# Two attentions with heads: where the normalised rows of one batch are turned, and which engine scales those of the last batch

### What is the reference?

```python
def _layernorm(x, axis=-1, eps=1e-05):
    m = jnp.mean(x, axis=axis, keepdims=True)
    v = jnp.var(x, axis=axis, keepdims=True)
    return (x - m) / jnp.sqrt(v + eps)
...
x = x + jnp.tanh(g_xattn[0]) * _L0_xattn_ref(_layernorm(x), ctx_1024, ctx_1024, ...)
x = x + jnp.tanh(g_ffn[0]) * _L0_ffn_ref(_layernorm(x), ...)
x = x + jnp.tanh(g_xattn[1]) * _L1_xattn_ref(ctx_1024, ctx_1024, _layernorm(x), ...)
x = x + jnp.tanh(g_ffn[1]) * _L1_ffn_ref(_layernorm(x), ...)
...
```

### What does the change do?

LNT moves from unit 32 to unit 33 in the first attention's table. GpSimd's call of `normal` looks three units ahead there instead of two, so that it stays at unit 30. `normal` returns behind the power for the last batch, and VectorE's program gets the two scalings of that batch at its end, with the waits that GpSimd had. This last part is in both attentions.

```diff
--- before.py
+++ after.py
@@ -523,7 +523,7 @@
                       "TOK0": 22, "TOK1": 22, "BACK": 24, "WO": 26, "LNT": 32}
             else:
                 AT = {"K0": -6, "K1": -5, "Q0": -4, "Q1": -3, "NMT": 9, "V": 12, "AV0": 16, "AV1": 20,
-                      "TOK0": 22, "TOK1": 23, "BACK": 25, "WO": 27, "LNT": 32}
+                      "TOK0": 22, "TOK1": 23, "BACK": 25, "WO": 27, "LNT": 33}
             LAST = (NBATCH - 1) * UNITS + AT["LNT"]
             units = range(AT["K0"], LAST + 1)
 
@@ -627,6 +627,8 @@
 
                         pool.wait_ge(link, 6 * (b + 1))
                         pool.tensor_tensor(sm[:, 7, 0:2], sm[:, 6, 0:2], mhalf[:, 0:2], ALU.pow).then_inc(rstd, 1)
+                        if b == NBATCH - 1:
+                            return
                         pool.wait_ge(rstd, b + 1)
                         if b:
                             pool.wait_ge(a_full, a_no["LNT", b - 1] + 1)
@@ -646,7 +648,7 @@
                             if b == 0:
                                 pool.wait_ge(scaled, 1)
                             out_bias(b)
-                        b = due("LNT", unit + 2)
+                        b = due("LNT", unit + (3 if causal_l else 2))
                         if b is not None:
                             normal(b)
                         if causal_l:
@@ -841,6 +843,12 @@
                         b = due("WO", unit - 1)
                         if b is not None:
                             moments(b)
+                    last = NBATCH - 1
+                    dve.wait_ge(rstd, last + 1)
+                    dve.wait_ge(a_full, a_no["LNT", last - 1] + 1)
+                    for t in range(2):
+                        ins = dve.tensor_scalar(xs[:, t, :], x_of(last)(t), sm[:, 4, t:t + 1], sm[:, 7, t:t + 1], ALU.subtract, ALU.mult)
+                    ins.then_inc(xs_in, 1)
 
                 @block.tensor
                 def _(pe):
```

### What does the profiler show before the change?

One profiled execution on the slowest core, in us unless ns is written; L12 is line 12 of the kernel. 1 busy time (PEld: TensorE's weight loads), 2 busy tenths in 40 slices (PEclk: granted clock), 3 DMA queues, 4 the chain that ended last, 5 costly groups with the idle time before them and its releaser, 6 DMA issues. The chain is left out here.

```text
span 1566.8 us, 29003 instructions
## 1 busy us (share of the span) xinstructions
PE 1389.0 (89%) x9586; PEld 1121.1 (72%) x9587; DVE 685.2 (44%) x2234; ACT 660.4 (42%) x1482; POOL 505.8 (32%) x563
## 2 busy tenths in 40 slices
PE   5999987999999999889997999976677999868798
PEld 3566765789999997657775889964455777746687
DVE  4666734400000004457762500015852654437885
ACT  3255543144444442236654344434343444325452
POOL 4355541022222221032322022215407734322530
PEclk9799998999999999979998999986879999989899
DMA  8500005456665654000001846640034876110000
GB/s 284 166 2 1 2 1 179 157 169 200 194 210 191 204 195 129 0 14 15 15 15 48 265 145 193 213 139 1 0 133 160 264 244 212 44 54 1 1 27 27
DMA packets 114273, 176.92 MB, mean 113 GB/s; under 512 B 20571, under 2 KB 90861, under 8 KB 113529
## 3 DMA queue, kind: packets, MB, share of 16 engines
q1 hardware_dynamic: 103999, 147.40, 29.9%
q0 software_dynamic: 10176, 28.24, 5.1%
HBM read 136.21 MB, written 39.35 MB: 112 GB/s over the span
## 5 line engine op out<-in xcount | busy, mean ns | idle before, releaser
L1442 ACT ACTIVATE kT<-ps,b_sb 128x128 f32<-128x128 f32 x312 | 114.7, 368 | 155.7 <-PE ps L1557 134.7
L718 ACT ACTIVATE wbuf<-ps 128x512 f32<-128x512 f32 (+1 forms) x256 | 123.6, 542 | 84.8 <-PE ps L963 84.3
L1557 PEld LDWEIGHTS ps<-qT,wbuf 128*128 128x128 f32 x1248 | 145.4, 192 | 3.9 <-issue 1.9
L1557 PE MATMUL ps<-qT,wbuf 128*128 128x128 f32 x1248 | 145.7, 275 | 1.7 <-issue 1.7
L1567 PE MATMUL ps<-L0f_second,kT 128*128 x624 | 141.1, 379 | 0.0
L277 POOL TENSOR_TENSOR sm<-sm,mhalf 128x4 f32<-128x4 f32 (+1 forms) x40 | 42.8, 1069 | 266.7 <-DVE sm L272 266.7
L1567 PEld LDWEIGHTS ps<-L0f_second,kT 128*128 128x128 f32 x624 | 115.5, 190 | 14.1
L963 PE MATMUL ps<-nmT_r,sel_r 32*128 32x256 f32 (+1 forms) x512 | 110.1, 426 | 0.0
L765 DVE CUSTOM_DVE_ANT_0 ps<-ps,ts 128x128 f32<-128x128 f32 (+1 forms) x256 | 83.2, 391 | 46.2 <-PE ps L939 46.2
L768 DVE TENSOR_REDUCE nmax<-ps 128x2 f32<-128x512 f32 x128 | 80.5, 684 | 31.8 <-PE ps L939 31.7
L1968 ACT ACTIVATE kT<-ps,b_sb 128x128 f32<-128x128 f32 x152 | 55.6, 368 | 72.8 <-PE ps L2055 62.8
(11 more groups left out here) (458 smaller groups left out, 3152.0 us busy)
## 6 DMA issues: line engine op xcount, KB each, us to landing
wbuf<-in_L_w SPq DMA_DIRECT2D x66, 1024.0 KB, 5.1
tree_rows<-rt SPq DMA_DIRECT2D x3, 3151.0 KB, 23.1
prob<-tree_rows SPq DMA_DIRECT2D x69, 137.0 KB
tree_outputs<-probT SPq DMA_DIRECT2D x69, 128.0 KB
L0f_second<-in_L_w SPq DMA_DIRECT2D x8, 1024.0 KB, 11.8
ts<-in_L_b SPq DMA_DIRECT2D x58, 128.0 KB, 2.9
wbuf<-in_L_rec SPq DMA_DIRECT2D x3, 2048.0 KB, 9.0
expert_rows<-vbuf SPq DMA_DIRECT2D x2, 2048.0 KB, 10.5
```

The costliest lines, as they stand in the source:

```text
L718: act.activation(PT[:, k, :, q0:], ps[:, a_bank("ST", b, k), :].rearrange("p (h s) -> p h s", h=2)[:, :, q0:], ACT.Exp, scale=scale).then_ ...
L1442: act.activation(hs[:, f, :], hidden(f), func, bias=b1_sb[:, v, f:f + 1]).then_inc(h_in, 1)
L1557: ins = pe.matmul(hidden(f), first[v][:, kk, f * P:(f + 1) * P], xgT[:, kk, :], start=(kk == 0), stop=(kk == KD - 1))
```

### How long did it take before?

| what | value |
|---|---|
| median of 3 runs | 1569.21 us (1568.17 to 1570.72) |
| the profiled execution, its own time | 1568.48 us |
| its span in the trace | 1566.8 us |
| TensorE matmul busy | 1389.0 us (89% of the span) |
| TensorE weight load busy | 1121.1 us (72%) |
| VectorE busy | 685.2 us (44%) |
| ScalarE busy | 660.4 us (42%) |
| GpSimd busy | 505.8 us (32%) |
| mean granted TensorE clock | 0.945 of full speed |

### What was predicted before the run?

TensorE was taken as the bound, its waits lying in the two attentions' drains. -0.2 - 2.66 - 0.6 - 3.55 + 0.4 = -6.6 us from 1568.48 gave 1561.9, plus 0.73 to the runs' median: 1562.6, range 1560.0 to 1566.0.

### Faster or slower?

The edit saved 0.65% of the run time.

| | time, us | against before |
|---|---|---|
| before, median of 3 | 1569.21 (1568.17 to 1570.72) | |
| changed, median of 3 | 1558.72 (1558.25 to 1561.77) | 0.9935 [0.9916, 0.9955] |
| the same kernel again (`both_again`), median of 7 | 1559.97 (1555.93 to 1564.01) | 0.9937 [0.9915, 0.9958] |

Single runs also spread more than the three of before had shown: in the second comparison the kernel before ran 30 times, from 1562.69 to 1575.71 us.

What follows compares the result with a forecast made beforehand.

Steps and rivals of the forecast that it cites:

- What bounds it: TensorE, busy 89% of the span; its remaining waits stand nearly all in the last 25 us of each attention.
- The rival in which the whole gain of the first drain is taken back: Experts' phase: a load or gather ends at a time earlier work sets, only 1.8 us arrive, 1567.4; chance 0.08.
- The steady part: First attention before its drain: TensorE busy 19.98 of 20 us, so moving LNT there gains nothing by coming earlier.
- the maxima: Batch 7's transposed scores wait 0.21 us for ScalarE's copy of the maxima; LNT now lies between: -0.2, booked once.
- LNT(5): First attention's drain: LNT(5) runs in idle time behind BACK(6), so WO(6) comes 0.58 us earlier.
- LNT(6): First attention's drain: BACK(7) goes ahead of LNT(6); WO(7) starts 2.66 us earlier, including the 0.58 of WO(6).
- WO(7)'s clock: First attention's drain: WO(7), 3.75 us at low clock, gets half the step to the second attention's 2.44: -0.6.
- the first rival: Larger gain by the clock: WO(7) in 1.96 us (-1.2), short low stretches behind the barriers (-1.1), 1560.3; chance 0.13.
- VectorE's scaling: End of both drains: batch 7's two scalings in 0.73 us, power to LNT(7) 0.90 us; -1.77 and -1.78, together -3.55.
- The clock behind the barriers: Routing matmuls after each attention start at half clock, 4.8 and about 3.4 us; +0.4, ends -0.7 and +1.4.
- The range: 1560.0 to 1566.0 us: from the larger-gain rival up to 1564.4 plus 1.5 for the spread of three runs.
- the rival of the PSUM banks: TensorE stands for bank evictions in six LNTs of the first attention, 1.96 us each: 1574.4, slower; chance 0.03.

Runs made afterwards that it cites:

- move_only: The changed kernel without VectorE's scaling: LNT one unit later in the first attention, GpSimd still scales every batch; 0.9974 against the kernel before, 4.1 us less.

### Why was the prediction wrong?

- **What bounds it** held for the drains: most of the gain lies in them, on TensorE's own path, and their lead passed the barrier whole (9.23 us at LNT(7) of batch 7 and at the next phase's first matmul). It did not hold for the steady part, of which the prediction said that "nothing that merely comes earlier there is worth anything", and 1.6 us of the lead were lost later in the phase of experts. The rival in which the whole gain of the first drain is taken back did not come true, but a smaller loss of that kind is there, and its larger part is unexplained.
- **The steady part** was mis-sized: "the same four transposes at another place in a full TensorE program", booked at -0.2 with the maxima. It was 1.01 us, from the starts of WO. A busy TensorE hid three things in its busy time: the step between unlike matmuls, a wait under another matmul, and the new stand for a bank, which takes 0.33 us back. The wait of the earlier trace rows, for which the -0.2 was booked, did go; the interval it lies in gained 0.10.
- **LNT(5)**: 0.58 us forecast; WO(5) to WO(6) went from 16.08 to 15.50. Right.
- **LNT(6)**: 2.08 us forecast at the lower clock (2.66 less 0.58), 2.06 measured there (`move_only`). At full clock, which was the commoner case (five traces of six), 2.49.
- **WO(7)'s clock** is the step that failed most: "I take half of the step to it: -0.6". In all four traces of the changed kernel WO(7) took 1.89 us, against 3.65 in the mean of the old order: -1.8, and -1.86 in the kernel's own two traces. Over all six traces of the new order the mean is 2.18, about -1.5. Even the whole step to 2.44 would have been short, and that row was one draw of a time that lies anywhere from 1.89 to 3.58. "Over 1 us of idle time between BACK(7) and LNT(6)" did not lose the clock in five traces of six. I had named this as the first rival at 0.13. Its first half, the fast WO(7), was the commoner case; its second half, short low stretches behind the barriers, was not seen. The Trainium skill ("TensorE: Matmul & The Clock Gate", Part 1) says that the number of matmuls run slow at a start varies between runs of one kernel. The first projections agree, at 3.67 or 5.37 us in the same code; the 1.89 and 3.62 us of WO(7) in one and the same order show the like in the middle of a kernel.
- **VectorE's scaling** was right: 0.91 us for 0.90, 0.73 for the pair, 0.41 for one. The estimate from the Trainium skill ("VectorE: DVE Perf Modes", "The perf-mode tier table"), 0.29 us for one, did not come true; the trace's price did.
- **The clock behind the barriers**, +0.4, was sized too low, and this hid gain: it was low for about 5.7 and 5.4 us in the changed trace (4.8 and 3.4 before), a loss of some 0.5 and 1.0 us at half of the difference, just past my end of +1.4. The other three traces of the changed kernel have 5.4 to 5.7 and 5.3 to 5.4 us, those of the old order 2.8 to 4.8 (unfilled) and 3.0 to 5.3.
- **The range** added the spread of three runs. Thirty runs of the same kernel spread over 13 us, and the first projections alone give or take 1.7.

By the traces, the parts that come back every time are 1.0 + 0.6 + 2.1 + 3.5 = 7.2 us; the clock in the first drain adds about 1.5 for WO(7) and up to 0.4 for LNT(6). That makes 8.7 to 9.1, which lies in both intervals. Two more terms of the clock are of like size and cancel, as an estimate from the means of these few traces: WO(7) of the second attention, 1.3 us shorter where the first has the new order, and the longer low stretches behind both barriers, 0.9 and 0.6 us at half of the difference. The remaining microsecond of the measured 10 is within the intervals' width and has no cause shown.

Of the rival of the PSUM banks one stand came, of 0.33 us in place of six of 1.96. That TensorE was busy 19.99 of 20 us between 180 and 200 us does not speak against it: such a stand shows as busy.

### What carries over to other kernels?

Where a pipeline runs dry, order what each engine does by which chain ends last, not by batch: a step for the batch before must not stand in front of the last batch's step, and a helper engine that is three times slower is only free while something hides it. Count a short TensorE idle time twice, once as waiting and once as the clock it may cost the matmuls behind it, and take the price from all places of the same order, in more than one trace. Filling such a gap with idle matmuls is a cheap test of that. And do not take a TensorE that is busy all the time for one that never waits: the distance between the starts of the same step in two traces shows what the busy share hides.

### What did the runs show of the hardware?

- 2.13 us of matmuls that nothing reads made the eight behind them take 1.97 us instead of 3.75, and the kernel 2.4 us faster (0.8 to 3.9).
- With the old order's gaps of 2.9 and 1.0 us WO(7) took 3.45 us or more in all three traces; with two gaps of 1.1 to 1.2 us it ran at full clock in five of six. In the second attention, always in the new order, it ran at full clock in the six traces whose first attention had LNT(6) behind BACK(7), and in none of the other four. The same code at the start of the program ran its first projections in 3.67 or in 5.37 us, by the run.
- Four 128x128 transposes cost TensorE 0.43 us behind four others and 0.59 between matmuls on 32 columns and matmuls on 32 rows, although it shows as busy in both.
- A matmul that needed a PSUM bank started 0.15 us behind the end of that bank's eviction. This cost 0.33 us, with TensorE recorded as busy and no such wait in the view of waits.
